# Quarter sums of two long convolutions: one SBUF block and 256-column operations instead of pairs of 128 in PSUM and SBUF

## The chip, the cores and the metric

The kernel runs as one program on the 8 cores of one Trainium2 chip. Each core takes one of the 8 sequences of the batch (512 tokens, 128 channels, float32) through the whole network; the cores exchange nothing. The metric is the device time of the slowest core in microseconds (us). TensorE multiplies matrices, VectorE (DVE in the rows), ScalarE (ACT) and GpSimd (POOL) work on elements, SyncE (SP) issues transfers. Each runs its own instruction list in order, and they wait for each other on semaphores only.

## The reference, cut to what matters

Four blocks, each behind a layer norm and added to its input: a gated long convolution, two layers of local attention with a gated feed-forward part, causal attention, and a mixture of 8 experts. The change lies in the first one:

```
p = (einsum('bld,de->ble', x, proj_w) + proj_b).reshape(B, L, order + 1, D)
v = p[:, :, 0, :]
for stage in range(2):
    vf = rfft(v, n=512); ff = rfft(filter_time[stage], n=512)
    conv = irfft(vf * ff, n=512)[:, :L, :]
    v = conv * p[:, :, stage + 1, :]
x = x + v
```

The two convolutions are circular over the 512 tokens, and the second takes the gated result of the first.

## The kernel before

**How a convolution is done.** The Fourier transforms are matmuls with cosine and sine tables. The 512 tokens are folded about their middle into quarters of 128 rows: sums and differences of a quarter and its mirror, then sums and differences of those, so that four 128x128 matmuls do a transform. A convolution with index `i` (0 or 1) has these stages:

- `cvA` (TensorE, L570): four matmuls of the folded input `sd` with the forward tables, into one PSUM bank.
- `cvB` on VectorE (L1090): products with the filter's spectrum, `m1` (512 columns) and `m2` (two times 256). `cvB` on TensorE (L581): nine matmuls back, into an `inner` and an `outer` bank of PSUM. `cvB` on ScalarE (L835) copies `inner` to SBUF (`zd`).
- `cvC` (VectorE, L1101): the quarters are unfolded. Four sums or differences of `outer` (PSUM) and `inner` (SBUF), 128 columns each; of the results two go to the second half of the `outer` bank (`mixed`, PSUM) and two to `eo` (SBUF). Then two combining operations of 256 columns, `mixed` with `eo[:, 1]`, into `m1`. Then two products with the gates, read from PSUM banks that `hyG` filled.
- `cvI` (VectorE, L1078), only in front of the second convolution: folds the gated result again. Four sums or differences of 128 columns of `lower` (PSUM) and `hu` (SBUF), two into `first_sums` (second half of the same PSUM bank), two into `eo`; then two combining operations of 256 columns into `sd`.

All of VectorE's tensor-with-tensor operations go through the helper `tt` (L1010) and so show as L1011 in the profile. SBUF buffers `yT`, `sdT`, `sd`, `m1`, `m2`, `eo`, `zd` and `hu` are views of one tensor, `arena`; `ps` is the PSUM.

**What stands around it.** The order of every engine is written out by hand in `PROGRAM`. VectorE: `lnA lnA lnB lnB bf sd cvB cvC cvI cvB cvC xadd lnA xadd lnB ...`. TensorE: `... cvA cvB hyG warm spec cvA warm cvB warm warm warm hyO warm warm warm xT warm warm qkv ...`, where `hyG` makes the gates, `spec` the spectrum of the second filter from weights alone (L567), `warm` is four filler matmuls on zeros (L519), `hyO` turns two quarters of the result round (L598) and `xT` transposes the normed input of the next block (L608). ScalarE: `spec`, the copy of `cvB` and rounding copies of weights (`split`). GpSimd: `lnA lnA split split split split split split rope0 split lnA lnA ...`. There `split` (L1357) is the low half of 512 weight columns, weights minus their rounded copy, and `rope0` (L1346) makes two rope tables of 512 columns; both read two SBUF buffers and write a third. They start when ScalarE's `split` copies and the weight transfers are done. `xadd` (VectorE, L1123) adds the result to `x`, one operation from `hu` (SBUF) and one from the bank of `hyO` (PSUM) for each pair of tiles; layer norm, `xT` and the projections follow. `bf` (L1063), ahead of the first convolution, folds the input in two steps, the second from SBUF alone (`eoT`).

Of the kernel before, what the change touches and what calls it, by code (L numbers as in the profile page):

```python
# [7 lines left out]
B, L, D = 8, 512, 128  # L8
# [300 lines left out]
def n_of(event, key, nth=None):  # L309

    stage, per = EVENTS[event]
    return ORDER_IN[stage][key] * per + (per if nth is None else nth)


def build(nc, packs, x_dram, pack_dram, out):
# [4 lines left out]
    with ctx:  # L320
# [7 lines left out]
        for name, pack in packs.items():  # L328
            pack_sb[name] = qT[0][0:1, 0:3 * D] if name == "row" else sb(f"pack_{name}", [P, sum(v.size // P for v in pack.values())])[:, :]
            at = 0  # L330
            for part, v in pack.items():
                n = v.size // len(v)
# [33 lines left out]
        def view(at, *dims):  # L366
            return shaped(arena[:, at:at + int(np.prod(dims))], *dims)

        yT, eoT, sdT, sd = view(0, L), view(512, 2, 2, P), view(1024, 4, P), view(1536, 4, D)
        m1, m2, eo, zd = view(2048, 4, D), view(2560, 4, D), view(3072, 2, 2, D), view(512, 2 * D)  # L370
        spec_s = shaped(spectra[:, 0:ORDER * 4 * D], ORDER, 2, 2 * D)
        hu = view(3584, T, D)
# [37 lines left out]
        sem = {e: ctx.enter_context(nc.semaphore(e)) for e in EVENTS}  # L410
# [10 lines left out]
        def bank(stage, key, tag):  # L421
            return ps[:, PLAN[stage, key, tag][0], :]
# [569 lines left out]
        def _(dve):  # L992
# [17 lines left out]
            def tt(o, i0, i1, op):  # L1010
                return v.tensor_tensor(o, i0, i1, op)  # L1011

            for stage, key in program_of("vector"):
                if stage == "lnA":

                    j, p = key
# [18 lines left out]
                elif stage == "lnB":  # L1035
                    j, p = key
# [5 lines left out]
                elif stage == "xT":  # L1042

                    l, p = key
                    dve.wait_ge(sem["xT_sb"], n_of("xT_sb", key))
                    o, n = bank(stage, key, "T"), min(CP, L - 1 - p * CP)
# [5 lines left out]
                elif stage == "fT":  # L1052
                    l, p = key
# [3 lines left out]
                elif stage == "zT":  # L1057
                    j, p = key
# [19 lines left out]
                elif stage == "cvI":  # L1078

                    i = key[0]  # L1080
                    spare = bank("cvB", (i - 1,), "outer")
                    lower, first_sums = (spare[:, n * 2 * D:(n + 1) * 2 * D].rearrange("p (q d) -> p q d", q=2) for n in range(2))
                    dve.wait_ge(sem["cv_out"], n_of("cv_out", (i - 1,)))
                    for m, op in enumerate((ALU.add, ALU.subtract)):
                        tt(first_sums[:, m, :], lower[:, 0, :], hu[:, 2, :], op)
                        tt(eo[:, m, 1, :], lower[:, 1, :], hu[:, 3, :], op).then_inc(sem["cvI_step"], 1)
                    dve.wait_ge(sem["cvI_step"], n_of("cvI_step", key))
                    tt(sd[:, 0:4:3, :], first_sums, eo[:, :, 1, :], ALU.add)
                    tt(sd[:, 1:3, :], first_sums, eo[:, :, 1, :], ALU.subtract).then_inc(sem["cv_in"], 1)
                elif stage == "cvB":  # L1090

                    dve.wait_ge(sem["spec_sb"], n_of("spec_sb", key, 1))
# [8 lines left out]
                elif stage == "cvC":  # L1101

                    i = key[0]
                    dve.wait_ge(sem["cvZ_sb"], n_of("cvZ_sb", key))
                    dve.wait_ge(sem["cvZ_ps"], n_of("cvZ_ps", key))
                    outer, mixed = (bank("cvB", key, "outer")[:, n * 2 * D:(n + 1) * 2 * D].rearrange("p (q d) -> p q d", q=2)
                                    for n in range(2))
                    inner = zd.rearrange("p (q d) -> p q d", q=2)
                    for m, op in enumerate((ALU.add, ALU.subtract)):
                        tt(mixed[:, m, :], outer[:, 0, :], inner[:, 0, :], op)  # L1110
                        tt(eo[:, 1, m, :], outer[:, 1, :], inner[:, 1, :], op).then_inc(sem["cvC_step"], 1)
                    dve.wait_ge(sem["cvC_step"], n_of("cvC_step", key, 2))
                    tt(m1[:, 0:2, :], mixed, eo[:, 1], ALU.add).then_inc(sem["cvC_step"], 1)
                    tt(m1[:, 2:4, :], mixed, eo[:, 1], ALU.subtract).then_inc(sem["cvC_step"], 1)
                    for half in range(2):
                        dve.wait_ge(sem["hyG_ps"], n_of("hyG_ps", (half,)))
                        at = slice(2 * half, 2 * half + 2)
# [5 lines left out]
                elif stage == "xadd":  # L1123

                    p = key[0]
# [8 lines left out]
                elif stage == "ssq":  # L1134

                    l, t, n = key
# [7 lines left out]
                elif stage == "rope":  # L1144

                    l, t, n = key
# [46 lines left out]
                elif stage == "sh":  # L1193

                    l, p = key
# [12 lines left out]
                elif stage == "fl":  # L1208
                    l, p = key
# [7 lines left out]
                elif stage == "w1":  # L1217
                    l, p, j = key
                    n = HJ[j][1]
# [4 lines left out]
                elif stage == "w2":  # L1224
                    l, p = key
# [7 lines left out]
                elif stage == "add2":  # L1233
                    p = key[0]
                    dve.wait_ge(sem["y_b2"], n_of("y_b2", (DEPTH - 1, p)))
                    tt(x[:, of_pair(p), :], x[:, of_pair(p), :], y[:, of_pair(p), :], ALU.add).then_inc(sem["x2"], 1)
                elif stage == "l1p":
                    p = key[0]
# [4 lines left out]
                elif stage == "sc":  # L1243
                    p = key[0]
# [15 lines left out]
                elif stage == "av1":  # L1260
                    p = key[0]
# [17 lines left out]
                elif stage == "gate":  # L1279

                    p = key[0]
# [33 lines left out]
                elif stage == "gb":  # L1315
                    p = key[0]
# [3 lines left out]
                elif stage == "exB":  # L1320

                    p, e = key
# [99 lines left out]
```

## Time and profile before

| | us |
|---|---|
| three runs | 181.59, 184.04, 191.11 |
| median | 184.04 |
| the profiled execution, its own time | 182.03 |
| its span on the slowest core (first to last instruction) | 179.3 |
| spans of the 8 cores | 178.6 to 179.3 |
| busy on core 6: TensorE, VectorE, ScalarE, GpSimd | 159.5, 121.4, 111.4, 70.0 |
| VectorE in `cvC` of key 0 and `cvI`, first to last instruction | 17.44 to 21.60 |
| VectorE in `cvC` of key 1 | 26.18 to 28.76 |

The span lies inside the time; what is left over is start and end of the program. A row of a timeline gives the start of an instruction, its duration, engine, line, operation and operands, and in brackets how long the engine had been idle and what ended that. On VectorE a following operation can start some 0.08 us before the end of the one in front of it, so the durations of a row with x2 are less than twice that of one.

### The profile page before, as it was taken

Reading aid. Unit: us, or ns where it says so; the run is one execution under the profiler, and the core shown is the slowest. Engines: PE = TensorE matmul, PEld = TensorE weight load, DVE = VectorE, ACT = ScalarE, POOL = GpSimd, SP = SyncE. Lnnn points to the kernel's source line nnn. Section 1 sums busy time; section 2 is a strip of 40 time slices with the busy share of each in tenths; the row PEclk is TensorE's granted clock in tenths of the full one; section 3 lists DMA queues with packets and bytes.
Section 4 is the critical chain, followed back from the end, with each engine's and each line's share of the span. In section 5 each row is a group of like instructions: output and inputs, shape, how many; then the busy total and the mean of one; then the engine's idle time right before and its main releaser. Section 6 shows DMA issues by size and latency. Waiting matters only on the chain.

```text
span 179.3 us, 4279 instructions; the slowest of 8 cores (178.6 to 179.3 us)
## 1 busy us (share of the span) xinstructions
PE 159.5 (89%) x1524; PEld 138.9 (77%) x1524; DVE 121.4 (68%) x408; ACT 111.4 (62%) x291; POOL 70.0 (39%) x76
## 2 busy tenths in 40 slices
PE   6699986699979798999998897879999999999993
PEld 6598885576757587998785776868988898999992
DVE  3723749799968438467989865283679747997463
ACT  2131661269999995807989999559247576636530
POOL 0300786257999743411589985020111110010000
PEclk9999999999999999999999999999999999999999
DMA  5899998023200010000023101000000000000000
GB/s 141 252 319 317 324 354 291 13 52 71 61 4 0 0 33 4 4 0 4 0 61 87 36 0 33 0 4 0 2 4 0 2 4 0 0 0 5 29 0 29
DMA packets 3814, 11.38 MB, mean 63 GB/s; under 512 B 465, under 2 KB 1746, under 8 KB 3410
## 3 DMA queue, kind: packets, MB, share of 16 engines
q1 hardware_dynamic: 3376, 10.79, 20.3%
q10 hardware_dynamic: 418, 0.33, 0.6%
q8 instruction: 12, 0.20, 0.4%
q14 instruction: 8, 0.07, 0.1%
HBM read 8.99 MB, written 0.26 MB: 52 GB/s over the span
## 4 chain that ended last, share of the span: by engine, by line
PE 50%; ACT 14%; DVE 14%; POOL 11%; issue 7%; DMA 2%; DVEq 0%; ACTq 0%; POOLq 0%
PE ps L790 8%; POOL t L1400 5%; PE ps L685 4%; PE ps L496 4%; POOL t L1394 4%; PE ps L499 4%; PE ps L497 3%; PE ps L722 3%; ACT spectra L910 2%; PE ps L519 2%; PE ps L567 2%; DMA x<-in_x 2%; PE ps L656 2%; PE ps L624 2%; ACT sq L862 2%
## 5 line engine op out<-in xcount | busy, mean ns | idle before, releaser
L519 PE MATMUL ps<-still 128*128 128x256 f32 x136 | 21.8, 306 | 1.5 <-DVE qT L1004 1.5
L519 PEld LDWEIGHTS ps<-still 128*128 128x128 f32 x136 | 18.8, 204 | 1.7 <-DVE qT L1004 1.5
L1362 POOL TENSOR_TENSOR rs<-rs,neg_half 128x2 f32<-128x2 f32 x8 | 5.7, 710 | 35.4 <-DVE rs L1011 35.3
L910 ACT ACTIVATE spectra<-ps,peak 128x128 f32<-128x128 f32 x64 | 17.6, 407 | 2.1 <-DVE peak L1177 2.1
L988 ACT ACTIVATE pack_experts<-ps,pack_experts 128x256 f32<-128x256 f32 x32 | 12.9, 477 | 9.5 <-PE ps L499 6.1
L1177 DVE TENSOR_REDUCE peak<-ps 128x4 f32<-128x512 f32 x16 | 10.3, 684 | 8.4 <-PE ps L646 8.4
L790 PE MATMUL ps<-pack_experts 128*128 128x128 f32 x128 | 15.7, 275 | 0.0
L790 PEld LDWEIGHTS ps<-pack_experts 128*128 128x128 f32 x128 | 15.1, 192 | 0.5 <-issue 0.5
L1400 POOL TENSOR_TENSOR t<-t,ss 128x512 f32<-128x512 f32 x12 | 12.5, 1047 | 3.5 <-ACT ss L875 3.1
L1357 POOL TENSOR_TENSOR wqkv_lo<-pack_attn,wqkv_hi 128x512 fp32r<-128x512 f32 x6 | 7.6, 1285 | 12.9 <-ACT wqkv_hi L825 12.9
L1329 DVE SCALAR_TENSOR_TENSOR x<-ps,lg,x 128x128 f32<-128x128 f32 x32 | 9.7, 346 | 2.5 <-PE ps L790 2.3
L862 ACT ACTIVATE sq<-ps 128x512 f32<-128x512 f32 x16 | 9.4, 604 | 2.3 <-PE ps L492 1.5
L1143 DVE TENSOR_REDUCE ss<-sq 128x8 f32<-128x512 f32 x16 | 10.6, 677 | 0.1
L920 ACT COPY pT<-ps 128x512 f32<-128x512 f32 x16 | 9.6, 653 | 1.7 <-PE ps L656 1.7
L624 PE MATMUL ps<-pack_permute,t 128*128 128x128 f32 x48 | 7.7, 282 | 3.3 <-POOL t L1400 3.1
L811 ACT ACT_TABLE_LOAD x7 | 9.0, 1283 | 2.5 <-issue 2.4
L1394 POOL TENSOR_TENSOR t<-t 128x512 f32<-128x512 f32 x8 | 10.3, 1292 | 0.2
L489 PE MATMUL ps<-wqkv_hi,hT_hi 128*128 128x512 f32 x24 | 10.3, 428 | 0.0
L492 PE MATMUL ps<-wqkv_hi,hT_lo 128*128 128x512 f32 x24 | 9.9, 412 | 0.4 <-DVE hT_lo L1011 0.2
L496 PE MATMUL ps<-zT_hi,e_w_hi 128*128 128x256 f32 x32 | 9.8, 305 | 0.0
L656 PE MATMUL ps<-pack_permute,spectra 128*128 128x128 f32 x64 | 9.7, 279 | 0.0
L670 PE MATMUL ps<-vskew,pT 128*64 128x65 f32 x128 | 8.9, 224 | 1.0 <-issue 1.0
(216 smaller groups left out, 472.3 us busy)
## 6 DMA issues: line engine op xcount, KB each, us to landing
pack_experts<-in_experts SPq DMA_DIRECT2D x1, 2120.0 KB, 26.1
vskew<-arena SPq DMA_DIRECT2D x14, 130.0 KB, 2.3
pack_attn<-in_attn SPq DMA_DIRECT2D x1, 1280.0 KB, 15.2
pack_ffn<-in_ffn SPq DMA_DIRECT2D x2, 601.0 KB, 18.8
pack_attn<-in_attn SPq DMA_DIRECT2D x1, 1152.0 KB, 19.8
pack_filters<-in_filters SPq DMA_DIRECT2D x1, 768.0 KB, 7.9
pack_dft<-in_dft SPq DMA_DIRECT2D x1, 704.0 KB, 9.8
pack_rope<-in_rope SPq DMA_DIRECT2D x1, 640.0 KB, 11.3
```

What stands on the lines that cost most here:

```text
L489: mm(o, acts[0], weights[0], start=True, stop=False)
L496: mm(o, weights[0], acts[0], start=True, stop=False)
L519: last = mm(o[:, 0:CP], still[:, 0:P], still[:, 0:CP], start=True, stop=True)
L624: last = tr(o[:, j * P:(j + 1) * P], src[:, j * P:(j + 1) * P], ident)
L656: last = tr(o[:, j * P:(j + 1) * P], src[:, par, j, :], ident)
L790: last = mm(o[:, n * D:(n + 1) * D], eh[ring("exA", key, 4)][:, c, n * P:(n + 1) * P], w["e_w2"][:, e, c, :], start=c == 0, stop=c == EH / ...
L862: activation(sq[:, n * HEADS:(n + 1) * HEADS, :].rearrange("p h d -> p (h d)"), bank("qkv", key, "o"), ACT.Square).then_inc(sem["sq_sb"], 1)
L910: last = activation(pr[g][:, par, j, :], o[:, j * FRAME:(j + 1) * FRAME], ACT.Exp, bias=peak[:, g, par, j:j + 1])
L988: activation(eh[ring("exA", key, 4)][:, c, :], bank(stage, key, "h")[:, c * CP:(c + 1) * CP], ACT.Relu, bias=w["e_b1"][:, e, c:c + 1]).the ...
L1143: v.reduce_sum(ss[:, g4, 0, of_heads], sq[:, of_heads, :], AX).then_inc(sem["ss"], 1)
L1394: g_.tensor_tensor(t1[g4][:, n, :, :], t1[g4][:, n, :, :], t2[g][:, n, :, :], ALU.add).then_inc(sem["roped"], 1)
L1400: g_.tensor_tensor(t1[g4][:, n, :, :], t1[g4][:, n, :, :], ss[:, g4, 2, of_heads].unsqueeze(2).to_broadcast([P, HEADS, DH]), ALU.mult).the ...
```

## The change

In `cvI` and `cvC` the results of the four first sums all go to `eo` in SBUF, and each pair of sums of 128 columns becomes one operation of 256 columns: the two quarters of `outer` (or `lower`) are taken together with the two of `inner` (or `hu`), and the output goes to `eo[:, :, m, :]`. The combining operations now read `eo[:, 0]` and `eo[:, 1]`. The second half of the PSUM bank isn't used any more. Waits and semaphore counts stay: `cvI_step` and `cvC_step` get the same number of increments. Nothing outside these two stages of VectorE is changed; `cvC` runs twice, `cvI` once.

```diff
                 elif stage == "cvI":
 
                     i = key[0]
-                    spare = bank("cvB", (i - 1,), "outer")
-                    lower, first_sums = (spare[:, n * 2 * D:(n + 1) * 2 * D].rearrange("p (q d) -> p q d", q=2) for n in range(2))
+                    lower = bank("cvB", (i - 1,), "outer")[:, 0:2 * D].rearrange("p (q d) -> p q d", q=2)
                     dve.wait_ge(sem["cv_out"], n_of("cv_out", (i - 1,)))
                     for m, op in enumerate((ALU.add, ALU.subtract)):
-                        tt(first_sums[:, m, :], lower[:, 0, :], hu[:, 2, :], op)
-                        tt(eo[:, m, 1, :], lower[:, 1, :], hu[:, 3, :], op).then_inc(sem["cvI_step"], 1)
+                        tt(eo[:, :, m, :], lower, hu[:, 2:4, :], op).then_inc(sem["cvI_step"], 1)
                     dve.wait_ge(sem["cvI_step"], n_of("cvI_step", key))
-                    tt(sd[:, 0:4:3, :], first_sums, eo[:, :, 1, :], ALU.add)
-                    tt(sd[:, 1:3, :], first_sums, eo[:, :, 1, :], ALU.subtract).then_inc(sem["cv_in"], 1)
+                    tt(sd[:, 0:4:3, :], eo[:, 0], eo[:, 1], ALU.add)
+                    tt(sd[:, 1:3, :], eo[:, 0], eo[:, 1], ALU.subtract).then_inc(sem["cv_in"], 1)
...
-                    outer, mixed = (bank("cvB", key, "outer")[:, n * 2 * D:(n + 1) * 2 * D].rearrange("p (q d) -> p q d", q=2)
-                                    for n in range(2))
+                    outer = bank("cvB", key, "outer")[:, 0:2 * D].rearrange("p (q d) -> p q d", q=2)
                     inner = zd.rearrange("p (q d) -> p q d", q=2)
                     for m, op in enumerate((ALU.add, ALU.subtract)):
-                        tt(mixed[:, m, :], outer[:, 0, :], inner[:, 0, :], op)
-                        tt(eo[:, 1, m, :], outer[:, 1, :], inner[:, 1, :], op).then_inc(sem["cvC_step"], 1)
+                        tt(eo[:, :, m, :], outer, inner, op).then_inc(sem["cvC_step"], 1)
                     dve.wait_ge(sem["cvC_step"], n_of("cvC_step", key, 2))
-                    tt(m1[:, 0:2, :], mixed, eo[:, 1], ALU.add).then_inc(sem["cvC_step"], 1)
-                    tt(m1[:, 2:4, :], mixed, eo[:, 1], ALU.subtract).then_inc(sem["cvC_step"], 1)
+                    tt(m1[:, 0:2, :], eo[:, 0], eo[:, 1], ALU.add).then_inc(sem["cvC_step"], 1)
+                    tt(m1[:, 2:4, :], eo[:, 0], eo[:, 1], ALU.subtract).then_inc(sem["cvC_step"], 1)
```

## Rows read from the trace of the kernel before

**Rows 1.** Spans and mean granted TensorE clock of two of the cores.
```profile
core 5: 179.2 us, clock 0.998
core 6: 179.3 us, clock 0.998
```

**Rows 2.** Chain of waits, core 6, 19 to 23 us: start, length, engine, line.
```profile
19.92 1.78 PE ps L567 x16
...
21.75 1.14 PE ps L579 x8
```

**Rows 3.** Timeline of VectorE, core 6, 18 to 30 us.
```profile
18.35 0.76 DVE L1011 TENSOR_TENSOR arena<-ps,arena 128x256 f32<-128x256 f32 x2
...
19.94 0.30 DVE L1011 TENSOR_TENSOR ps<-ps,arena 128x128 f32<-128x128 f32 x1
...
20.85 0.75 DVE L1011 TENSOR_TENSOR arena<-ps,arena 128x256 f32<-128x256 f32 x2
...
26.18 0.30 DVE L1011 TENSOR_TENSOR ps<-ps,arena 128x128 f32<-128x128 f32 x1 [1.84 <-PE ps L593]
26.62 0.29 DVE L1011 TENSOR_TENSOR arena<-ps,arena 128x128 f32<-128x128 f32 x1
...
27.34 0.76 DVE L1011 TENSOR_TENSOR arena<-ps,arena 128x256 f32<-128x256 f32 x2
28.02 0.74 DVE L1011 TENSOR_TENSOR arena<-arena,ps 128x256 f32<-128x256 f32 x2
...
29.95 0.28 DVE L1011 TENSOR_TENSOR x<-ps,x 128x128 f32<-128x128 f32 x1
```

**Rows 4.** Timeline of VectorE, core 6: the SBUF-only pair of `bf`.
```profile
8.84 0.76 DVE L1011 TENSOR_TENSOR arena<-arena 128x256 f32<-128x256 f32 x2
```

**Rows 5.** Timelines of VectorE and GpSimd at `xadd`: cores 6, 5, 0 in turn.
```profile
28.79 1.23 DVE L1011 TENSOR_TENSOR x<-x,arena 128x128 f32<-128x128 f32 x1
28.56 1.31 POOL L1357 TENSOR_TENSOR wqkv_lo<-pack_attn,wqkv_hi 128x512 fp32r<-128x512 f32 x1
...
28.85 0.65 DVE L1011 TENSOR_TENSOR x<-x,arena 128x128 f32<-128x128 f32 x1
28.09 1.26 POOL L1357 TENSOR_TENSOR wqkv_lo<-pack_attn,wqkv_hi 128x512 fp32r<-128x512 f32 x1
...
28.50 0.73 DVE L1011 TENSOR_TENSOR x<-x,arena 128x128 f32<-128x128 f32 x1
27.82 1.26 POOL L1357 TENSOR_TENSOR wqkv_lo<-pack_attn,wqkv_hi 128x512 fp32r<-128x512 f32 x1
```

**Rows 6.** Core 6, timelines at 139.6 us, and line L1362 with its min/median/max in ns.
```profile
139.58 0.42 DVE L1011 TENSOR_TENSOR x<-x,y 128x256 f32<-128x256 f32 x1
139.75 0.82 POOL L1362 TENSOR_TENSOR rs<-rs,neg_half 128x2 f32<-128x2 f32 x1 [2.35 <-DVE rs L1011]
...
L1362 POOL TENSOR_TENSOR rs<-rs,neg_half x8: 690/695/816, 5.2 to 158.4; 128x2 f32<-128x2 f32 x8
```

**Rows 7.** Timeline of GpSimd, core 6, 20 to 26 us.
```profile
20.26 1.28 POOL L1357 TENSOR_TENSOR wqkv_lo<-pack_attn,wqkv_hi 128x512 fp32r<-128x512 f32 x1
21.49 1.27 POOL L1357 TENSOR_TENSOR wqkv_lo<-pack_attn,wqkv_hi 128x512 fp32r<-128x512 f32 x1
...
24.83 1.28 POOL L1357 TENSOR_TENSOR wqkv_lo<-pack_attn,wqkv_hi 128x512 fp32r<-128x512 f32 x1 [0.57 <-ACT wqkv_hi L825]
```

**Rows 8.** Timeline of TensorE, core 6, 28 to 33 us: `hyO` and `xT`.
```profile
28.91 0.68 PE L598 MATMUL ps<-arena,pack_permute 128*128 128x128 f32 x4 [1.40 <-DVE arena L1011]
...
32.69 0.44 PE L608 MATMUL ps<-pack_permute,y 128*128 128x128 f32 x2 [1.67 <-DVE y L1039]
```

**Rows 9.** Windows, core 6: length; busy PE, PEld, DVE, ACT, POOL; PEclk, DMA, GB/s.
```profile
176.00:177.00 1.00, 0.29 (x3) 0.10 (x1) 0.71 (x3) 0.00 (x0) 0.00 (x0) 1.00 0.00 0
...
178.00:178.40 0.40, 0.00 (x0) 0.00 (x0) 0.00 (x0) 0.00 (x0) 0.00 (x0) 1.00 0.88 280
178.40:178.80 0.40, 0.00 (x0) 0.00 (x0) 0.00 (x0) 0.00 (x0) 0.00 (x0) 0.60 0.11 30
```

## The prediction

> **What bounds the kernel now.** I read the page first, then spans, the chain of waits, and the timelines of VectorE, GpSimd and TensorE over the convolution stage. The cores end within 0.7 us of each other, core 6 last at 179.3 us and core 5 at 179.2 [rows 1]. The stretch that the diff touches lies between 17.4 and 28.1 us. There GpSimd makes low halves and rope tables for later, and nothing on the chain waits for it. The chain runs through TensorE until 22.9 us and then alternates with VectorE. Spectrum matmuls (`spec`, L567) occupy TensorE from 19.92 to 21.70 us, and `cvA` of the second convolution starts at 21.75 [rows 2]. Its input was complete at 20.85 + 0.75 = 21.60 [rows 3]: only 0.15 us before, so VectorE is just not late.
>
> **The arithmetic saved.** Each site replaces four sums of 128 columns by two of 256. Before, from the first sum's start to the start of the combining operations: 20.85 - 19.94 = 0.91 us [rows 3]. Two 256-column operations in a row take 0.75 us, plus the 0.03 us with which the next one follows a finished writer: 0.78. The saving is 0.13 us at each of three sites. In `cvC` of key 0 and `cvI` it lies before `cvA`, where `spec` holds TensorE until 21.70 us anyway, so at most 0.05 is worth anything. In `cvC` of key 1 it is on the path. There the same four sums take 27.34 - 26.18 = 1.16 us, because the second starts 0.44 after the first (26.62) [rows 3]; this hole of 0.25 us may stay or vanish with the instruction. Pure arithmetic therefore brings 0.13 to 0.43 us, taken as 0.13: it is the hole's cause that no row shows.
>
> **What the new operands do.** The combining operations (`sd` in `cvI`, the first two writes to `m1` in `cvC`) read PSUM and SBUF before; now both inputs are in SBUF (`eo`). With an idle GpSimd that costs nothing: two such operations of 256 columns took 0.76 us [rows 4], as the PSUM pair does [rows 3]. With a busy GpSimd it does cost. The first `x` addition of `xadd` has both inputs in SBUF and 128 columns. On core 6 it took 1.23 us, on core 5 0.65, on core 0 0.73, instead of 0.29 [rows 5, 3]. In each case it ended 0.15 us after a GpSimd operation that had begun earlier: 28.56 + 1.31 = 29.87 against 28.79 + 1.23 = 30.02 on core 6, and in the same way 29.35 against 29.50 on core 5 and 29.08 against 29.23 on core 0 [rows 5]. VectorE operations with one PSUM input ran beside the same GpSimd stream undisturbed (0.74 for two at 28.02) [rows 3]. So the operation waits for the running GpSimd operation to end. For 256 columns add 0.42 - 0.29 = 0.13: it would end 0.28 us behind GpSimd. The reverse is there too: `rs` on GpSimd took 0.82 at 139.75 while VectorE's `x<-x,y` (both SBUF) ran to 140.00 [rows 6]; the median of that line's eight executions is 0.695, so a GpSimd operation held by the last 0.25 us of a VectorE one lost 0.12 us.
>
> The Trainium skill (SBUF — State Buffer, "Who interferes with whom") says that a VectorE instruction with two SBUF inputs contends with a GpSimd instruction that reads SBUF and that whichever is first holds the shared interface for its whole duration. By that rule the trace agrees (1.23 us for 0.29 us of work), and the change loses time here rather than gaining it.
>
> **The sum, on core 6.** `cvC` key 0: its combining operations start at 18.35 - 0.13 = 18.2 and are through by 19.0, as GpSimd's stream begins at 19.01, one operation ahead of the 20.26 one [rows 7]: no cost. `cvI`: first `sd` operation ready at 19.94 - 0.13 + 0.78 = 20.59, inside GpSimd's 20.26 to 21.54. It ends at 21.54 + 0.28 = 21.82. The second one has no row: no two such operations in a row meet a busy GpSimd in this trace. Lower bound: VectorE keeps the interface, and it ends 0.33 later, at 22.15. Middle: GpSimd's next operation, begun at 21.49 [rows 7] and pending, goes first; it ends 22.76 + 0.2, and the second `sd` at about 23.25. Upper bound: both wait for the pause in GpSimd's stream, which ends 0.57 before 24.83, at 24.26 [rows 7]; the second ends at 24.87. I take the middle one. GpSimd was asking before the second VectorE operation, and the `rs` row shows it resuming promptly. Against the upper one speaks that GpSimd is held only from a little behind its start (0.25 us of overlap cost it 0.12 [rows 6]), by which time a waiting VectorE has the interface.
>
> Then `cvA` starts 0.15 behind, at 23.4 instead of 21.75: +1.65 us. Nothing hides it, since TensorE and VectorE both wait in order; filler matmuls (`warm`) behind `cvA` wait too. `cvC` key 1 starts at 26.18 + 1.65 = 27.83, and its combining operations are ready at 28.61. GpSimd's last operation of the stream starts at 28.56; its stream restarts at 24.83 on ScalarE's signal, so a delay taken earlier is mostly gone. Either order of the two gives the same: first combining operation, GpSimd's 1.3 us and second one, ending at about 30.5 instead of 27.34 + 0.76 = 28.10. That is +2.4. The gate products follow 0.66 later (28.76 before). On core 6 `xadd` loses its own old stall: the `hyO` matmuls end at 28.91 + 0.68 = 29.59 [rows 8], but the PSUM addition started only at 29.95 [rows 3], so 0.3 us is recovered: +2.1. On core 5 its stall ended at 29.50, before `hyO`, and it keeps +2.4. Behind `x1` come layer norm, transposes and qkv in strict dependence, so the shift lasts. Core 5 ends near 181.6, core 6 near 181.4: +2.3 on the slowest.
>
> The profiled execution took 182.03 us with its 179.3 us span; the sum gives 184.3. The median of three runs, 184.04, lies 2.0 above it, so an absolute time can land that much higher with the same ratio, 1.013.
>
> **Rivals.**
> *VectorE keeps the interface for both.* `cvA` at 22.3, +0.55; `cvC` key 1 ready at 27.5, one stall until 28.64 + 0.28 = 28.9, second one 29.25, +1.15; then `xadd`'s own SBUF addition meets GpSimd's delayed last operation (to about 30.5). +0.9 on core 6, +1.2 elsewhere: 183.1. For it: VectorE starts its next operation 0.08 before the last one's end. Against: GpSimd asked first.
> *No contention with `eo`.* Only the saving stays, and on core 6 `xadd` still ends with GpSimd at 30.02: 181.8. For it, the 0.76 of [rows 4]; against it, three cores ended at the same 0.15 us behind GpSimd [rows 5].
> *VectorE held out until GpSimd pauses.* `cvA` at 25.0, +3.25; `cvC` key 1 then falls behind GpSimd's work and saves a little: +2.8 in all, 184.8.
> *The clock (the one that ends over 2% slower).* The stall leaves TensorE idle from 21.70 to 23.4, and between the fillers behind `cvB` and `hyO` about 2.1 us instead of 1.40 [rows 8]. At the end of the kernel TensorE stops at 176.3; the granted clock is 1.00 until 178.4, 0.60 in the next 0.4 us [rows 9], so it went from 2.4 GHz to the lower level, 1.2, with TensorE idle for some 2.1 to 2.5 us. Before the change the gaps in this stretch are 1.40 and 1.67 us [rows 8], both at 1.00. The case decides if such a gap brings the same fall. Price: `hyO` (0.68) and `xT` (0.44) [rows 8] double, 184.3 + 1.1 = 185.4 at the least; with the 3.3 us gap of the previous rival `cvA` (1.14 [rows 2]) doubles as well, 184.8 + 1.1 + 1.1 = 187.0; every matmul of the path behind them that still runs low adds its own length, so I take 186.5.
>
> **How the numbers follow.** One GpSimd operation between the pair (184.3) 0.42; VectorE keeps it (183.1) 0.28; held to the pause (184.8) 0.10; clock (186.5) 0.14; no contention (181.8) 0.06. Range 182.0 to 187.5: it leaves out no contention and the far end of the clock case, and has room for the spread of the runs. The likeliest case alone has 183.6 to 185.0. Over 2% is 3.6 us, about what a measurement of this kernel can tell from no change: only the clock case is slower by that (0.12, for the most of its 0.14), faster 0.01, within 0.87.
>
> **What would show it.** Right: in `cvI` one `sd` operation of over 1.2 us (0.42 before) ending 0.28 behind a GpSimd end, the second one likewise a GpSimd operation later; `cvA` behind VectorE instead of behind `spec`; the `m1` pair of `cvC` key 1 over 1.5 us instead of 0.76; everything from `xadd` on shifted as a block. Wrong: `sd` and `m1` pairs at 0.76 beside a busy GpSimd (no contention), one stall per pair (VectorE keeps it), both past 24.3 (pause), or a granted clock below 1.00 between 22 and 40 us.

## The result and the profile after

| | before | after |
|---|---|---|
| median of ten runs, us | 183.09 (180.97 to 191.11) | 184.56 (183.89 to 186.39) |
| profiled execution, us | 182.03 | 185.43 |
| core span at full clock, median, us | 179.1 | 181.3 |
| cores that lost clock | 2 to 7% | 54% |

The changed kernel is slower: the ratio is 1.0143, with a 95% interval from 1.0111 to 1.0175. The last two rows take each core of each run by itself; their figures for the kernel before come from its 53 executions beside the experiments. A core with a mean granted clock of 0.995 or more counts as at full clock, one between 0.97 and 0.995 as one that lost clock. In some executions, and in nearly all of those beside e1, e2, e3 and e8, some cores show a clock of only about 0.85: such cores are left out here, such executions are left out of the ratios, and these four experiments are judged by their other cores alone.

Spans and clocks of the cores in the profiled execution after. Before, three cores stood at 0.998, two of them in [rows 1], and none lower.

```profile
core 0: 182.6 us, clock 0.981
core 1: 181.2 us, clock 1.000
core 2: 183.5 us, clock 0.990
core 3: 181.2 us, clock 0.998
core 4: 181.4 us, clock 0.991
core 5: 182.5 us, clock 0.981
core 6: 183.6 us, clock 0.991
core 7: 181.7 us, clock 0.998
```

Cores 1 and 3 ran at full clock and had everything early enough. They are the clean ones to read the change from: 181.2 us each, against 178.9 and 179.0 before. The timeline of VectorE on core 1 answers to [rows 3] (start, length, engine, line, operation, tiles, shapes, count, and the idle time ahead).

```profile
16.96 0.76 DVE L1011 TENSOR_TENSOR arena<-ps,arena 128x256 f32<-128x256 f32 x2 [2.77 <-PE ps L593]
17.75 0.76 DVE L1011 TENSOR_TENSOR arena<-arena 128x256 f32<-128x256 f32 x2
...
19.46 0.75 DVE L1011 TENSOR_TENSOR arena<-ps,arena 128x256 f32<-128x256 f32 x2
20.25 2.56 DVE L1011 TENSOR_TENSOR arena<-arena 128x256 f32<-128x256 f32 x2
...
27.38 0.76 DVE L1011 TENSOR_TENSOR arena<-ps,arena 128x256 f32<-128x256 f32 x2 [1.84 <-PE ps L593]
28.17 2.10 DVE L1011 TENSOR_TENSOR arena<-arena 128x256 f32<-128x256 f32 x2
30.20 0.74 DVE L1011 TENSOR_TENSOR arena<-arena,ps 128x256 f32<-128x256 f32 x2
30.97 0.29 DVE L1011 TENSOR_TENSOR x<-x,arena 128x128 f32<-128x128 f32 x1
```

The sums (`arena<-ps,arena`) take 0.75 for two, as planned. The pair behind them (`arena<-arena`, both inputs in SBUF) takes 0.76 at 17.75, where GpSimd is idle, and 2.56 and 2.10 us in the other two places. Single operations of the first long pair (`sd`) and GpSimd's beside them, on core 1:

```profile
19.85 1.27 POOL L1353 TENSOR_TENSOR wqkv_lo<-pack_attn,wqkv_hi 128x512 fp32r<-128x512 f32 x1
20.25 1.15 DVE L1011 TENSOR_TENSOR arena<-arena 128x256 f32<-128x256 f32 x1
...
21.07 1.45 POOL L1353 TENSOR_TENSOR wqkv_lo<-pack_attn,wqkv_hi 128x512 fp32r<-128x512 f32 x1
21.32 1.48 DVE L1011 TENSOR_TENSOR arena<-arena 128x256 f32<-128x256 f32 x1
```

GpSimd ends at 19.85 + 1.27 = 21.12 and VectorE's first operation at 21.40, 0.28 behind. GpSimd's next one had begun at 21.07 and goes first. It ends at 22.52, and VectorE's second at 22.80, again 0.28 behind. GpSimd pays too: 1.45 instead of about 1.28 us [rows 7]. TensorE on core 1, as [rows 8] and the second row of [rows 2]:

```profile
22.95 1.13 PE L579 MATMUL ps<-arena,pack_dft 128*128 128x128 f32 x8 [1.73 <-DVE arena L1011]
31.08 0.68 PE L598 MATMUL ps<-arena,pack_permute 128*128 128x128 f32 x4 [2.38 <-DVE arena L1011]
34.56 0.44 PE L608 MATMUL ps<-pack_permute,y 128*128 128x128 f32 x2 [1.36 <-DVE y L1039]
```

`cvA` now waits for VectorE. `hyO` starts at 31.08; on this core it stood at 28.87 before, so the shift is 2.21 us, and it lasts to the end (178.9 to 181.2).

Cores 6, 2 and 7 reached the stage late: their first sum starts at 19.86, 18.52 and 17.93 us, where before the change all cores start between 17.14 and 17.52. On core 6 the chain comes through the transfer of `pack_dft`, and its clock was low from 15.4 to 18.7 us, all of it ahead of the changed work. On all three the `m1` pair of `cvC` key 0 meets GpSimd's stream as well, and the pair of key 1 falls behind it. Core 6:

```profile
19.86 0.76 DVE L1011 TENSOR_TENSOR arena<-ps,arena 128x256 f32<-128x256 f32 x2 [4.42 <-PE ps L593]
20.65 2.63 DVE L1011 TENSOR_TENSOR arena<-arena 128x256 f32<-128x256 f32 x2
...
24.76 1.60 DVE L1011 TENSOR_TENSOR arena<-arena 128x256 f32<-128x256 f32 x2
...
31.72 0.76 DVE L1011 TENSOR_TENSOR arena<-arena 128x256 f32<-128x256 f32 x2
```

The second loss is the clock. Windows of TensorE on core 5, after (length; busy TensorE; granted clock, DMA share, GB/s):

```profile
28.00:30.00 2.00, 0.82 (x7) 1.00 0.99 339
30.00:31.20 1.20, 0.00 (x0) 1.00 0.59 247
31.20:33.00 1.80, 1.77 (x14) 0.93 0.07 28
33.00:36.00 3.00, 2.00 (x10) 0.50 0.00 0
36.00:39.70 3.70, 3.70 (x15) 0.52 0.02 4
39.70:42.00 2.30, 2.30 (x14) 1.00 0.00 0
```

TensorE was idle for 2.41 us before `hyO` (1.40 before the change), and from 33 to 39.7 us the granted clock is at its lower level, 1.2 GHz. The layer norm's transposes and the first qkv matmuls lie in it (0.69 and 0.63 us instead of 0.44 and 0.39). Core 5 ends 1.3 us behind core 1. Before the change no window of this stretch showed it on any core. Cores 0 and 4 lose the clock at the same place. Core 2 loses it earlier, behind an idle time of 2.49 us in front of `cvA`, so that `cvB` runs at the lower level (same columns):

```profile
25.30:26.00 0.70, 0.70 (x6) 1.00 1.02 317
26.00:26.40 0.40, 0.40 (x5) 0.75 1.15 353
26.40:29.60 3.20, 3.11 (x15) 0.50 0.97 345
```

The two slowest cores of this execution, 6 and 2, are thus late ones with a clock loss elsewhere than between `hyO` and `xT`, and on core 6 that loss lies ahead of all changed work.

### The profile page after: what moved, and what is told of

The parts are those of the page before. It is cut to its first block, busy times and chain, and to the rows that moved or that the text cites. A ratio compares the mean times of both kernels' runs of the same rounds, so it can differ in the third digit from the quotient of the medians.

```text
span 183.6 us, 4273 instructions; the slowest of 8 cores (181.2 to 183.6 us)
## 1 busy us (share of the span) xinstructions
PE 161.6 (88%) x1524; PEld 140.6 (77%) x1524; DVE 122.8 (67%) x402; ACT 111.0 (60%) x291; POOL 70.6 (38%) x76
## 4 chain that ended last, share of the span: by engine, by line
PE 45%; DVE 14%; ACT 14%; POOL 10%; issue 8%; DMA 6%; SPq 1%; DVEq 0%; ACTq 0%; POOLq 0%
PE ps L790 8%; DMA pack_dft<-in_dft 6%; POOL t L1396 5%; PE ps L685 4%; DVE arena L1011 4%; PE ps L496 4%; POOL t L1390 3%; PE ps L499 3%; PE ps L497 3%; PE ps L722 2%; ACT spectra L910 2%; PE ps L656 2%; PE ps L587 2%; PE ps L624 2%; ACT sq L862 2%
## 5 line engine op out<-in xcount | busy, mean ns | idle before, releaser
L519 PE MATMUL ps<-still 128*128 128x256 f32 x136 | 22.0, 309 | 1.5 <-DVE qT L1004 1.5
L519 PEld LDWEIGHTS ps<-still 128*128 128x128 f32 x136 | 19.0, 207 | 1.6 <-DVE qT L1004 1.5
L1353 POOL TENSOR_TENSOR wqkv_lo<-pack_attn,wqkv_hi 128x512 fp32r<-128x512 f32 x6 | 8.1, 1362 | 13.8 <-ACT wqkv_hi L825 13.8
## 6 DMA issues: line engine op xcount, KB each, us to landing
pack_attn<-in_attn SPq DMA_DIRECT2D x1, 1152.0 KB, 18.7
```

The source lines that it names most:

```text
L519: last = mm(o[:, 0:CP], still[:, 0:P], still[:, 0:CP], start=True, stop=True)
```

## The experiments

Two theories at the outset. A: VectorE's combining operations are held by GpSimd's because both their inputs are now in SBUF. B: something in the 256-column form (the strided output block `eo`, the wider operation) is slow. A third question is what the clock adds and which gap costs it.

**e9, the change once more**, beside e4, e5 and e7.

> The changed kernel unaltered, beside the three others of this group. Expected as measured: ratio 1.014 to the kernel before; cores at full clock end near 181.3 us against 179.1, and about half of the undisturbed cores show a granted clock of 0.98 to 0.99.

184.74 us, ratio 1.0145 (1.0095 to 1.0195); 181.3 us at full clock, and 58% of the cores lost clock. The result repeats.

**e1, the change in `cvI` alone**: `cvC` is as before. The edit against the changed kernel:

```
-  outer = bank("cvB", key, "outer")[:, 0:2 * D]...
+  outer, mixed = (bank("cvB", key, "outer")[...] for n in range(2))
-  tt(eo[:, :, m, :], outer, inner, op)
+  tt(mixed[:, m, :], outer[:, 0, :], inner[:, 0, :], op)
+  tt(eo[:, 1, m, :], outer[:, 1, :], inner[:, 1, :], op)
-  tt(m1[:, 0:2, :], eo[:, 0], eo[:, 1], ALU.add)
+  tt(m1[:, 0:2, :], mixed, eo[:, 1], ALU.add)
```

> Only cvI has the new form; cvC is that of before. Interface theory (a VectorE operation with two SBUF inputs waits for the GpSimd operation that is running, and GpSimd's next one goes between two of them): the sd pair takes 2.3 to 2.6 us instead of 0.75, cvA of the second convolution starts some 1.7 us behind the end of the spectrum matmuls, cvC keeps its 0.76 us pairs, and the time rises by 1.3 to 1.7 us, ratio 1.007 to 1.009. Width theory (the 256-column sums with their strided output are what is slow): the two sums take over 0.76 us and the sd pair stays at 0.76. Clock theory (the loss is mostly TensorE running at the lower clock on some cores): the ratio is over 1.01 with this one stall, because a 1.7 us gap is already enough.

**e2, the change in `cvC` alone**: the mirror of it, with `cvI` as before (`first_sums` in PSUM).

> Only cvC has the new form (both executions); cvI is that of before. Interface theory: in cvC of key 0 the m1 pair takes 0.76 us where it is through before GpSimd's stream begins, and up to 2.7 where the stream began first; in cvC of key 1 the pair is ready near 27.0 us, inside the stream, and takes 1.6 to 2.1 us instead of 0.76. The time rises by 0.9 to 1.3 us, ratio 1.005 to 1.007, less than the 1.3 us of the stall since the SBUF addition of xadd lost up to 0.9 us before and meets the end of the stream anyway. Width theory: the sums take longer than 0.76 and the pairs 0.76.

VectorE on core 5 of e1, the `sd` pair:

```profile
20.39 2.41 DVE L1011 TENSOR_TENSOR arena<-arena 128x256 f32<-128x256 f32 x2
```

and of e2, the `m1` pair of key 1:

```profile
26.96 3.02 DVE L1011 TENSOR_TENSOR arena<-arena 128x256 f32<-128x256 f32 x2
```

At full clock e1 ends at 180.1 us (+1.0) and e2 at 179.8 (+0.7, from 13 cores only, 179.1 to 181.5). Both lie below what was expected (+1.3 to 1.7 and +0.9 to 1.3), and together they make 1.7 of the whole 2.2. The pair of key 1 in e2 took more than the expected 1.6 to 2.1 us. Each stalls only where its own pair has both inputs in SBUF. In e1 TensorE idled 1.53 to 1.63 us before `cvA` on six of the eight cores (1.58 on core 5), and 15% of the cores lost clock; the one that lost it in the trace, core 2, had idled 2.01 us. In e2 the gap before `hyO` grew to between 2.55 and 3.29 us on seven cores, and 62% of the cores lost clock.

**e3, both operands in SBUF, but the sums in 128 columns**: the layout of the change without its width.

```
-  tt(eo[:, :, m, :], outer, inner, op)
+  tt(eo[:, 0, m, :], outer[:, 0, :], inner[:, 0, :], op)
+  tt(eo[:, 1, m, :], outer[:, 1, :], inner[:, 1, :], op)
```

> Four sums of 128 columns as before, but all four into eo in SBUF, so that the combining operations read SBUF only, as in the changed kernel. This is the place of the operands without the width. Interface theory: the same stalls as in the changed kernel (sd pair 2.3 to 2.6 us), ratio 1.013 to 1.016 against 1.0143 of the changed kernel. Width theory: no loss, ratio 1.000 within 0.002, pairs at 0.76 us.

```profile
19.50 0.88 DVE L1011 TENSOR_TENSOR arena<-ps,arena 128x128 f32<-128x128 f32 x4
20.42 2.34 DVE L1011 TENSOR_TENSOR arena<-arena 128x256 f32<-128x256 f32 x2
```

These rows are from core 5. The sums take 0.88 instead of 0.75, the `sd` pair stalls as in the changed kernel, and the cores end at 181.3 at full clock with 60% losing clock: the same as the change. B is out: the width is harmless, and the place of the sums costs it.

**e8, no SBUF pair, but a delay**: the kernel before, with three more VectorE operations (one input in PSUM, results not used, 1.5 us) in front of `sd`.

```
+  tt(m2, whole, m1, ALU.add)
+  tt(sdT, whole, m1, ALU.add)
+  tt(zd, spare[:, 0:2 * D], hu[:, 2:4, :]..., ALU.add)
   tt(sd[:, 0:4:3, :], first_sums, eo[:, :, 1, :], ALU.add)
```

> The kernel before with three extra VectorE operations in cvI (512, 512 and 256 columns, each with one PSUM input, results unused) ahead of the sd pair: a delay of 1.6 us at the place of the stall, with no operation that has two SBUF inputs. If the stall costs just its length, wherever it comes from: cvA of the second convolution 1.5 us later than before, no stall in any pair, ratio 1.006 to 1.009, the same as e1 within 0.002. If the gap of TensorE also costs clock: granted clocks of 0.98 to 0.99 on some cores, as in the changed kernel (the cores of before were at 0.998 or more), and over 1.010. GpSimd's stream has 1.28 us per operation throughout.

180.1 us at full clock, as e1: `cvA` idles 1.58 us as there, and the delay costs 1.0, the same as the stall. VectorE on core 5 in `cvC` of key 1:

```profile
27.66 0.30 DVE L1011 TENSOR_TENSOR ps<-ps,arena 128x128 f32<-128x128 f32 x1 [1.84 <-PE ps L593]
27.87 0.28 DVE L1011 TENSOR_TENSOR arena<-ps,arena 128x128 f32<-128x128 f32 x1
```

Counted from the first sum of `cvC` key 0, this stage starts 1.52 us later than before on core 5, but `xT` only 1.27 later (16.21 instead of 14.94 us). The missing 0.25 is the hole of [rows 3]: the second sum now starts 0.21 behind the first instead of 0.44, though these instructions are the old ones. e1 shows the same on its core 5 (16.22 us, and 0.20). So a stall costs what the same delay costs, and the hole hangs on the moment and not on the form of the instruction. Of the cores of e8 2% lost clock: a gap of 1.58 us in front of `cvA`, by itself, does not cost it.

**e4 and e5, GpSimd out of the way**: GpSimd's first three `split` pieces wait for the end of `cvI`, its rope products for the combining operations of the second `cvC`, and the four other pieces come later in its order (two of them behind the stretch shown); e4 with the change, e5 without.

```
- split split split split split split rope0 split lnA lnA rsum ...
+ split split split rope0 lnA lnA split split rsum ...
+ if (name, n) == ("wqkv0", 0): pool.wait_ge(sem["cv_in"], n_of("cv_in", (1,)))
+ pool.wait_ge(sem["cvC_step"], n_of("cvC_step", (1,), 4))
```

> The changed kernel with GpSimd's work moved out of its way: the three wqkv0 pieces start behind cvI (wait on cv_in), the rope tables behind the m1 pair of the second cvC, the four pieces of w10 and wqkv1 go to gaps later in GpSimd's program. VectorE is not altered. Interface theory: all combining pairs take 0.76 us, the xadd addition 0.29, cvA of the second convolution starts right behind the spectrum matmuls again, cores end at 178.6 to 179.0 us (0.1 to 0.4 less than before), ratio 0.996 to 1.001, no loss of clock beyond before. If something else in the new form costs (width, operands in SBUF as such), the ratio stays over 1.005.

> The kernel before with the same move of GpSimd's work: what the move is worth without the change. Both theories: the xadd addition takes 0.29 us on all cores instead of up to 1.23, nothing else on the path changes, cores end at 178.8 to 179.1 us, ratio 0.998 to 1.000. The difference to the run with the change and the move is the arithmetic that the change saves, 0.13 to 0.4 us.

e4 took 182.24 us, ratio 1.0013 (0.9976 to 1.005); e5 181.68, 1.0004 (0.9967 to 1.0041). VectorE on core 1 of e4, and GpSimd beside it:

```profile
20.62 0.76 DVE L1011 TENSOR_TENSOR arena<-arena 128x256 f32<-128x256 f32 x2
...
26.75 0.76 DVE L1011 TENSOR_TENSOR arena<-arena 128x256 f32<-128x256 f32 x2
...
28.46 0.57 DVE L1011 TENSOR_TENSOR x<-x,arena 128x128 f32<-128x128 f32 x1
...
21.46 3.73 POOL L1355 TENSOR_TENSOR wqkv_lo<-pack_attn,wqkv_hi 128x512 fp32r<-128x512 f32 x3 [15.13 <-DVE arena L1011]
27.58 1.30 POOL L1342 TENSOR_TENSOR rope_c<-pack_rope,pack_attn 128x512 f32<-128x512 f32 x1 [2.39 <-DVE arena L1011]
```

All pairs are back at 0.76 on all cores, and the slowdown is gone. Expected for both was an `xadd` addition of 0.29; it met the moved rope product (0.57 here, 0.81 to 0.83 in e5), so that part missed. At full clock e4 ends at 178.8 and e5 at 179.1: the 0.3 us between them is what the change saves by itself, and the time does not show it. From the first sum of `cvC` key 0 to `xT` it is 14.71 against 14.95 us (core 1 of both).

**e6 and e10, GpSimd busy but not reading**: its subtraction for the low halves replaced by a fill with zero of the same columns; e6 with the change, e10 without. The rope products stay.

```
-  g_.tensor_tensor(split[name][1][:, at], flat(w[name])[:, at], split[name][0][:, at]..., ALU.subtract)
+  g_.memset(split[name][1][:, at]..., 0.0)
```

> The changed kernel in which GpSimd's subtraction for the low halves of the split weights (two SBUF inputs, one SBUF output) is replaced by a fill with zero of the same columns of the same tile: GpSimd is busy at the same points of its order and still writes SBUF, but reads nothing there. The low halves are left out of the computation by this. The rope product (rope0) stays as it was. Theory that GpSimd's reading is what holds VectorE: the sd pair and both m1 pairs take 0.76 us wherever only fills run beside them, and cvA starts right behind spec; the cores at full clock end at 178.8 to 179.1 us (as with GpSimd's work moved), the ratio is 0.99 to 1.005, and under 10% of the cores lose clock. Rival, any GpSimd operation that touches SBUF holds it: the pairs beside a fill take 1.5 to 2.6 us, and the span stays at 181. A fill shorter than the subtraction of 1.28 us would shorten GpSimd's stream too; then the place of the pairs against it has to be read from the trace.

> The kernel before the change with the same fill with zero in place of GpSimd's subtraction (the low halves are left out of the computation). It is the yardstick of the run beside it. The difference between the two at full clock is what the change saves by its arithmetic where nothing holds VectorE: 0.1 to 0.4 us, as between the two kernels with GpSimd's work moved (0.3). Against the kernel before: ratio 0.995 to 1.003; the x addition of xadd with both inputs in SBUF, 0.65 to 1.23 us beside the subtraction, takes 0.29 us if reading is what counts, and stays at over 0.6 if any operation counts.

Core 2 of e6, the first pair beside a fill; core 1, the last pair beside a rope product:

```profile
18.05 0.76 DVE L1011 TENSOR_TENSOR arena<-arena 128x256 f32<-128x256 f32 x2
18.22 0.52 POOL L1353 MEMSET wqkv_lo<- 128x512 f32 x1 [11.90 <-ACT wqkv_hi L825]
...
27.68 1.61 DVE L1011 TENSOR_TENSOR arena<-arena 128x256 f32<-128x256 f32 x2
27.36 1.31 POOL L1342 TENSOR_TENSOR rope_s<-pack_rope,pack_attn 128x512 f32<-128x512 f32 x1
28.60 0.53 POOL L1353 MEMSET wqkv_lo<- 128x512 f32 x1
```

Beside a fill, which writes SBUF and reads nothing, the pair keeps its 0.76. (The fill is also shorter than the subtraction, 0.52 us, and another instruction; a GpSimd operation with one SBUF input was not tried.) Beside the rope product, with two SBUF inputs, it is held once, to 0.28 behind its end (28.67); the fill that follows does not get between, and the second operation ends 0.34 later: 29.29. On cores 0 to 6 the last pair takes 0.96 to 1.62 us. That is why e6 kept some loss, 182.74 us, 179.3 at full clock against 179.0 for e10 (181.53 us), where no loss was expected, nor more than 10% of the cores with a clock loss; the ratios to the kernel before are 1.005 (1.0013 to 1.0087) and 0.9975 (0.995 to 1.0). Part of that is a late copy on ScalarE (below). It also kept a clock loss on 39% of the cores. Before `hyO` its TensorE idled 2.22 to 2.57 us on cores 0, 1, 2, 5 and 6; cores 5 and 6 of these show 0.991 and 0.989. In e10 the gap is 1.40 and 2% lost clock. Its `xadd` addition takes 0.29 us on all cores, but GpSimd's rope products have ended by then, so that says nothing about reading.

**e7, the change with five more groups of filler matmuls** around `cvA` and `hyO`:

```
- ... spec.2 cvA.3 warm.4 cvB.71 warm.0 warm.2 warm.4 hyO.3 ...
+ ... spec.2 warm.4 warm.4 warm.4 cvA.3 warm.4 cvB.71 warm.0 warm.2 warm.4 warm.4 warm.4 hyO.3 ...
```

> The changed kernel with five more groups of four filler matmuls on TensorE, three ahead of the second cvA and two ahead of hyO, in the gaps that the stalls open (1.5 to 1.7 and 2.2 to 2.5 us). The stalls of VectorE stay. Clock theory: cores at full clock still end near 181.3 us, but the share of cores with a lowered clock falls from about one half to under one in ten, and the slowest core with it: ratio 1.009 to 1.012 instead of 1.014. If the clock does not hang on these gaps, the share and the ratio stay.

TensorE on core 5: the fillers (L519) fill most of the gap.

```profile
29.15 1.56 PE L519 MATMUL ps<-still 128*128 128x256 f32 x8
31.33 0.68 PE L598 MATMUL ps<-arena,pack_permute 128*128 128x128 f32 x4 [0.62 <-DVE arena L1011]
```

The share of cores that lost clock fell from 58 to 6%, with the stalls all there (a 1.85 and a 2.06 us pair on this core) and the full-clock span at 181.5. So the clock loss comes from TensorE's gaps, not from the stalls as such. The time, 184.06 us, ratio 1.0137 (1.0076 to 1.0198), is 0.7 below that of e9, but the ratio of 1.009 to 1.012 that was expected did not come; the intervals overlap, so what the fillers are worth in time is not shown. In the profiled execution one core lost clock at about 11.6 us, ahead of all changed work.

Full-clock spans in us and the share of cores that lost clock, in one list:

```
before 179.1  2 to 7%   | after 181.3  54%      | e9 181.3  58%
e1     180.1  15%       | e2    179.8  62%      | e3 181.3  60%   | e8 180.1  2%
e4     178.8  8%        | e5    179.1  3%       | e6 179.3  39%   | e10 179.0  2%
e7     181.5  6%
```

## Why the prediction came out as it did

**The number.** 184.3 us was named against a given median of 184.04: read so, it says that nothing measurable happens, and it was wrong. The kernel became 1.4% slower, outside the interval of no change. The failing step is "The profiled execution took 182.03 us with its 179.3 us span; the sum gives 184.3". It anchored an absolute time on one execution, noticed that the median of three lay 2.0 above, and left both standing. The shift of +2.3 on the given median would be 186.3. Against the median of ten (183.09) it is 185.4, and the measured 184.56 lies between the sums on 182.03 and on 183.09. The ratio that the text gives, 1.013, is inside the measured interval of 1.0143; 184.56 over 1.0143 puts the kernel before at 182.0, and beside e9 its median is 181.6, so the profiled execution was closer to the normal time than the three runs were. That 184.3 lies 0.3 from 184.56 is in part luck: the sum has nothing for the clock, and core 6, for which it was added up, came late and was held at `cvC` key 0 too. A forecast should name its ratio as the claim and carry the same ratio onto the stated median.

**The arithmetic saved.** 0.78 from the first sum to the combining operations was forecast, and it is 0.79 (19.46 to 20.25). The hole of 0.25 in `cvC` key 1 is gone in the new form, but it also went without the change when the stage came later (e8), and where no stall covers it an idle 0.16 to 0.18 us appeared in front of the products. The reading that `spec` holds `cvA` anyway, so that "at most 0.05" is saved there, was wrong: `cvA` starts 0.15 behind its input in e4 and in e5 as it did before, and in e4 it stands 1.88 us behind the start of `spec` instead of 2.00, so 0.12 is saved. All in all it is 0.24 to 0.3 us (e4 against e5), within the stated 0.13 to 0.43.

**Waiting, and 0.28 behind GpSimd.** Right to the hundredth: 21.12 to 21.40 and 22.52 to 22.80. e3 shows that the operands' place is the cause and e4 that GpSimd's work beside it is; e6 points to GpSimd's reading, since a GpSimd operation that only writes does not hold the pair. The Trainium skill (SBUF — State Buffer, "Who interferes with whom") says that two SBUF inputs on VectorE contend with a GpSimd instruction that reads SBUF; the runs agree, with 0.76 us beside a fill (e6) and 2.56 beside subtractions (core 1 after).

**One GpSimd operation between the two.** The middle of three cases was taken with 0.42, and every such pair showed it where another reading operation was pending. With only a fill pending (e6) VectorE kept on.

**`cvA` at 23.4, `cvC` key 1 +2.4.** Counted from the start of `spec`, `cvA` on core 1 moved from 21.72 - 19.72 = 2.00 to 22.95 - 19.28 = 3.67 us: +1.67, where +1.65 was forecast; cores 3 and 5 give 1.46 (23.20 - 19.74) and 1.45 (23.07 - 19.62) against 2.00 each. On the clock of the run it came 1.2 to 1.4 later, as the stage began up to 0.4 earlier in that execution. At `hyO` the shift on the clock of the run is 2.21 on core 1 and 2.27 on core 5 (28.96 to 31.23); counted from the start of `spec` it is 2.65 on core 1 (9.15 to 11.80) and 2.46 on core 5 (9.15 to 11.61), against the forecast 2.4. At full clock the span grew by 2.2 (forecast 2.3).

**`cvC` key 0 "no cost".** This step missed on three of eight cores: 2.63 us on core 6, 2.74 on core 2, 2.64 on core 7. It rested on GpSimd's stream starting 0.8 us behind the pair in one execution; that lead moves by more than that from core to core. The total there was much the same, since the later pairs then fell behind the stream: from the first sum to `xT` cores 6 and 7 took 17.17 and 17.20 us, core 3 17.19. But TensorE's gap moved with it, from `hyO` (1.31 on these cores) to `cvA` (2.37 to 2.49).

**The clock.** The prediction made it a rival with 0.14 and put it at nothing in the sum. Its mechanism was the right one (gap before `hyO` "about 2.1 us instead of 1.40"; measured 2.16 to 2.41 on cores 0, 1, 3, 4 and 5), and its place, `hyO` to `xT`, on cores 0, 4 and 5, though not on core 2. It struck 54% of the cores (core 6 of the profiled execution ahead of the changed work), and a core that lost clock ended 0.6 us later in the median (181.9 against 181.3). The slowest of eight cores sets the time, and in all ten runs of the changed kernel that is a core that lost clock. The slowest core's median span is 182.5, against 179.6 for the kernel before beside e9: +2.9, where the full-clock shift is +2.2. By this estimate some 0.7 us of the loss is the clock's. e7, with few clock losses left, speaks for 0.3 to 0.5: its slowest core is at 182.2 in the median, 0.3 below the 182.5 of e9, with the full-clock median 0.2 higher. How large the clock's share is within that stays open. The price of 186.5 for the rival was too high: the lower clock covers about 6.7 us on core 5, and that core ended 1.3 later than core 1.

## What to carry to other kernels

When a VectorE operation comes to have both inputs in SBUF, ask what GpSimd reads at that time, and count, for each such VectorE operation, the rest of the running GpSimd operation plus 0.28 us (256 columns here, 0.15 for 128), and do so for each of a pair in a row, since GpSimd's pending operation goes between. An instruction count that falls by two per site (0.3 us here) does not pay for one such meeting (1.0 us at full clock in e1). Moving GpSimd's work away removes the meeting, but here it left no gain in the time (e4). When such a wait lengthens TensorE's pause in front of a dense stretch, add the clock, and as the slowest of eight cores counts, a loss that may strike half of them belongs in the sum.

## What the runs showed beyond the prediction

- VectorE can lose twice in one operation. On core 5 of e2 it began 0.03 us ahead of GpSimd's next operation, while the one before it was in its last 0.08 us (25.73 + 1.31 = 27.04), and still waited for both:

```profile
26.96 1.61 DVE L1011 TENSOR_TENSOR arena<-arena 128x256 f32<-128x256 f32 x1
26.99 1.30 POOL L1344 TENSOR_TENSOR rope_s<-pack_rope,pack_attn 128x512 f32<-128x512 f32 x1
```

  It ended at 28.57, 0.28 behind 28.29. With the second operation the pair took 3.02 us for 0.76 of work, the largest loss seen.
- GpSimd's operations that meet such a pair grow from 1.28 to 1.45 us, so the stream of before (three in 3.75 us) takes 3.92 on core 1.
- Gaps of TensorE of up to 1.6 us left the clock alone on nearly all cores (e8, e10: 2%). In the profiled executions each core whose clock fell in or behind the changed work had idled 1.92 us (core 7 of e3) or more before `cvA` or `hyO`, and of the 34 cores with such gaps 19 lost it there. The fall came between the last 0.3 us of the gap (core 6 of e6) and 1.5 us behind it (core 5 after, near 32.8 us), and lasted some 3 to 7 us. Why one core with a gap of 2.38 (core 1 after) keeps its clock and another with 2.41 (core 5) loses it stays open.
- In the profiled executions of e4, e5, e6 and e10 two to five cores waited for ScalarE's copy of `zd` in front of `cvC` key 1, for up to 2.59 us instead of the 1.84 that ends with TensorE. The copy stands in ScalarE's order behind `split` pieces, and those wait for the transfer of `pack_attn`. The profiles before and after show none of it. Part of e4's and e6's time is this; how often it strikes the unchanged kernel was not measured.
